# Transposing and summing two tiles at a time in the last stage of a decoder layer

### What is the reference?

```python
def _L0_ffn_ref(x, controller, f1, bias, f2):
    B, L, d = x.shape
    t = controller.shape[1]                       # 32 experts, groups of 32 tokens
    grouped = x.reshape(B, L // t, t, d)
    logits = jnp.einsum('bgtd,des->bgtes', grouped, controller)
    logits = logits + jnp.linspace(0.0, 1e-06, t, dtype=logits.dtype).reshape(t, 1, 1)
    perm = (logits == jnp.max(logits, axis=-3, keepdims=True)).astype(x.dtype)
    dispatched = jnp.einsum('bgtd,bgtes->bgesd', grouped, perm)
    inner = jax.nn.relu(jnp.einsum('bgesd,desf->bgesf', dispatched, f1) + bias)
    intermediate = jnp.einsum('bgesf,esfd->bgesd', inner, f2)
    out = jnp.einsum('bgesd,bgtes->bgtd', intermediate, perm)
    return out.reshape(B, L, d)
...
x = _layernorm(x + _L0_ffn_ref(x, ...), axis=-1)   # x: 16 x 256 x 256, float32
```

### What does the change do?

The loop of TensorE over the last stage takes steps of two tiles: the transposes of tiles n + 2 and n + 3, and then the sums of tiles n and n + 1. The number of instructions, the buffers, the waits inside both functions and the other engines' programs are unchanged.

```diff
             busy(5)
             unit_done(pe, NQ - 2)
             unit_done(pe, NQ - 1)
-            for n in range(-2, NT):
-                if n + 2 < NT:
-                    inter_transpose(n + 2)
-                if n >= 0:
-                    collect(n)
+            for n in range(-2, NT, 2):
+                for i in range(2):
+                    if n + 2 < NT:
+                        inter_transpose(n + 2 + i)
+                for i in range(2):
+                    if n >= 0:
+                        collect(n + i)
```

### Where does the old version spend its time?

One profiled execution on the slowest core, in us unless ns is written; L12 is line 12 of the kernel. 1 busy time (PEld: TensorE's weight loads), 2 busy tenths in 40 slices (PEclk: granted clock), 3 DMA queues, 4 the chain that ended last, 5 costly groups with the idle time before them and its releaser, 6 DMA issues.

```text
span 1389.8 us, 25203 instructions
## 1 busy us (share of the span) xinstructions
PE 1327.0 (95%) x9839; PEld 995.5 (72%) x9839; DVE 1122.6 (81%) x1627; ACT 719.0 (52%) x1377; POOL 727.0 (52%) x1009
## 2 busy tenths in 40 slices
PE   9856999999999999999999999999999999999898
PEld 4444868686868686868687868777878676867775
DVE  1459889898989898998898889898989986546567
ACT  1443565555555555555555555555555544336564
POOL 0543374747474746464646565656565646342434
PEclk9988999999999999999999999999999999999999
DMA  9462112222222222222223222212221216002412
GB/s 373 145 202 61 57 54 58 71 57 71 61 68 62 69 60 76 60 70 57 65 54 86 57 65 59 73 56 68 59 73 45 73 42 179 1 17 93 154 39 85
DMA packets 57548, 110.36 MB, mean 79 GB/s; under 512 B 9438, under 2 KB 38102, under 8 KB 56278
## 3 DMA queue, kind: packets, MB, share of 16 engines
q1 hardware_dynamic: 40342, 62.17, 14.7%
q0 software_dynamic: 14848, 41.96, 10.8%
q10 hardware_dynamic: 2240, 4.63, 0.9%
HBM read 98.50 MB, written 10.22 MB: 78 GB/s over the span
## 4 chain that ended last, share of the span: by engine, by line
PE 74%; DVE 13%; another core or an unknown queue 4%; POOL 3%; issue 3%; ACT 2%; DMA 1%; SPq 0%; POOLq 0%; ACTq 0%; DVEq 0%
PE side_bank L379 43%; PE score_bank L379 27%; DVE cand_val L1146 4%; DVE cand_idx L1149 4%; DVE x_sum L1172 2%; PE score_bank L748 2%; POOL exp L1397 1%; POOL v_rows L1369 1%; PE side_bank L748 1%; DVE den_recip L1197 1%; DVE top_weight L1168 1%; DVE dispatchedT L1307 1%; ACT exp L904 1%; DMA kT<-den_scratch 0%
## 5 line engine op out<-in xcount | busy, mean ns | idle before, releaser
L892 ACT COPY score_row<-score_bank 128x512 f32<-128x512 f32 x512 | 299.0, 591 | 112.9 <-PE score_bank L379 58.2
L1369 POOL DMA_INDIRECT v_rows<-in_V,top_idx x256 | 249.1, 973 | 130.3 <-issue 74.7
L1146 DVE MAX8 cand_val<-score_row 128x8 f32<-128x2048 f32 x128 | 291.7, 2279 | 30.1 <-ACT score_row L892 27.8
L1149 DVE FIND_INDEX8 cand_idx<-cand_val,score_row 128x8 uint32<-128x2048 f32 x128 | 292.5, 2285 | 0.0
L1397 POOL TENSOR_SCALAR exp<-exp,exp_bound 128x256 f32<-128x256 f32 x512 | 246.9, 498 | 85.6 <-ACT exp L904 84.0
L379 PE MATMUL score_bank<-keysT_hi,qT_hi 128*128 128x512 f32 x512 | 217.2, 424 | 20.6 <-ACT score_row L892 19.1
L379 PE MATMUL score_bank<-keysT_lo,qT_hi 128*128 128x512 f32 x512 | 205.2, 401 | 0.0
L379 PE MATMUL score_bank<-keysT_hi,qT_lo 128*128 128x512 f32 x512 | 204.7, 400 | 0.0
L904 ACT ACTIVATE exp<-side_bank 128x512 f32<-128x512 f32 x256 | 139.1, 595 | 94.4 <-PE side_bank L379 84.5
L379 PE MATMUL side_bank<-qT_heads,kT 64*128 64x256 f32 x1024 | 146.1, 404 | 3.4 <-ACT exp L904 3.4
L1172 DVE SCALAR_TENSOR_TENSOR x_sum<-v_rows,top_weight,x_sum 128x256 f32<-128x256 f32 x256 | 137.0, 535 | 9.4 <-DMA v_rows<-in_V,top_idx 0.3
(11 more groups left out here) (200 smaller groups left out, 2282.1 us busy)
## 6 DMA issues: line engine op xcount, KB each, us to landing
kT<-den_scratch SPq DMA_DIRECT2D x62, 256.0 KB
f_quads<-in_f POOLq DMA_DIRECT2D x32, 256.0 KB, 3.6
comp_then_wqkv_raw<-in_comp SPq DMA_DIRECT2D x6, 1024.0 KB, 18.0
xT_by_step<-in_xTs SPq DMA_DIRECT2D x4, 1024.0 KB, 8.6
keysT_raw<-in_KmT ACTq DMA_DIRECT2D x8, 512.0 KB, 10.6
xT_in<-in_xT SPq DMA_DIRECT2D x16, 256.0 KB
x_sum<-in_x SPq DMA_DIRECT2D x32, 128.0 KB, 2.0
ctxT_in<-in_ctxT SPq DMA_DIRECT2D x16, 256.0 KB
```

Of the source, the lines that this page charges most:

```text
L892: nc.scalar.copy(srow[n // PER % 2][:, i * CB:(i + 1) * CB], scb[n % 3]).then_inc(sem("score_evac"), 1)
L1146: own(nc.vector.max(cv[:, tile, cs], srow[g % 2][:, :]))
L1149: nc.vector.max_index(ci[:, tile, cs], cv[:, tile, cs], srow[g % 2][:, :]).then_inc(sem("cand_done"), 1)
L1369: pool.indirect_dma_start(out=vg[:, k, :], out_offset=None, in_=V_rows, in_offset=bass.IndirectOffsetOnAxis(ap=i8[:, tile, k:k + 1], axis=0))\
```

### How long did it take before?

| | |
|---|---|
| median of 3 runs | 1390.09 us (1389.33 to 1392.59) |
| profiled execution: time, span | 1391.58 us, 1389.8 us |
| granted TensorE clock, mean | 0.984 of full |
| PE busy, whole span | 1327.0 us (95%) |
| DVE busy, whole span | 1122.6 us (81%) |
| ACT busy, whole span | 719.0 us (52%) |
| last stage, 1328 to 1389.8 us | 32 tiles |
| 1340 to 1360 us: PE, DVE, ACT, POOL busy | 20.00, 15.56, 12.69, 10.34 us |
| granted clock, 1340 to 1375 us | 1.00 |

### What was predicted before the run?

TensorE was taken to set the last stage's time until the last sum; 3.74 us saved up to tile 28's sum plus 0.4 us in DVE's work behind it made 4.1 us, so 1386.0 us, range 1384.6 to 1388.9.

### Faster or slower?

About level: a run takes 0.38% less time than it did.

The changed kernel takes 1384.87 us (median of 8 runs, 1381.27 to 1385.65), the kernel before 1389.71 us (8 runs, 1386.37 to 1392.59). The ratio estimated from these runs is 0.9962, with a 95% interval from 0.9953 to 0.9972: 5.3 us less, between 3.9 and 6.5 us. It is not the quotient of the two medians, which are 4.8 us apart.

A forecast was written before the change was run, and what follows sets the result against it.

The forecast's parts named there:

- The main cause: Last stage, where TensorE sets the time: half of the changes between transposes and sums go, a pair taking 0.335 us less.
- The terms of the sum: Last stage: 3.74 us up to the sum of tile 28 and 0.4 us behind it, in all 4.1 us saved.
- a change into a sum: Start of the old stage: transposes take 0.955 us a tile, 1.16 to 1.17 when a sum follows; 0.21 us.
- a change back: End of the old stage: a second sum adds 0.43 us, against 0.57 us when transposes follow; 0.14 us.
- a pair of 3.125 us: Steady part, two tiles: 0.955 + 1.17 + 0.43 + 0.57 = 3.125 us instead of 3.46.
- the first sum 0.95 us later: Start of the stage: tile 3 is transposed before the first sum, which then starts at 1332.29.
- the sum of tile 28 3.74 us earlier: Fourteen pairs after the first sum: tile 28's sum starts at 1376.04, not at 1379.78.
- 0.4 us at VectorE's end: Behind tile 28's sum: DVE works back to back, 1.33 us a tile, without its 0.31 us wait before tile 29.
- ScalarE's copy: Steady pair: ACT's second copy waits for the first sum, ending about 0.8 us into the next transposes, before its sum.
- The strongest way to the slower side: Last stage: changes cost nothing, longer fill stays, each pair waits some 0.3 us: 1395 us; slower by over 0.3%: 0.05.
- longer fill: Start of the stage, in the slower-side case: the later first sum stays as a cost, giving 1390.9 us.
- the last one, from 4.1 us to a side of 0.3%: Whole kernel: saving just at 0.3% (4.17 us); 0.43 faster by more, 0.52 within, 0.05 slower by more.

### Why the saving was foreseen but not the side of 0.3%

**The main cause was right.** The kernel is faster because TensorE, which sets the time of the last stage, changes less often between transposes and sums. A pair of tiles takes 3.12 us in place of 3.46. Moving one single transpose between the two sums of a pair, so that the changes are back and all else stays, returned the pair to 3.46 us and the kernel to the time before (ratio 0.9998, 0.9988 to 1.0008). Pairs for half of the tiles gave 2.71 of the 4.20 us by which pairs throughout shorten the stage. Transposes three tiles ahead of the sums without pairs gave nothing: 1.73 us a tile, and a stage longer by 0.56 us.

**The terms of the sum held.** The prediction read a change into a sum as 0.21 us and a change back as 0.14 us from the two ends of the old stage, and from them a pair of 3.125 us; measured 3.12. It put the first sum 0.95 us later against the stage's start (measured 0.96), the sum of tile 28 3.74 us earlier (3.80), and 0.4 us at VectorE's end (0.40). It said that ScalarE's copy, held back by the pair's first sum, would still be in time, ending 0.8 us into the next transposes: it ends 0.83 us in. The stage saved 4.20 us where 4.1 were forecast.

**The strongest way to the slower side did not come about.** It had the changes cost nothing, and 0.3 us of waiting in each pair. Both parts fell: a pair saves 0.34 us of changes, and in the steady part TensorE waits for no copy and no sum. Its 1390.9 us for the longer fill alone is also not what its terms give: 1390.09 and 0.95 us are 1391.0 us. The run with transposes three tiles ahead shows that such a fill costs 0.56 us, since VectorE's work at the end gives 0.40 us back.

**The step that failed is the last one, from 4.1 us to a side of 0.3%.** The prediction set the stage's saving of 4.1 us against the bound of 0.3% (4.17 us) and gave the larger chance, 0.52, to a time within 0.3%, with 0.43 for more. Measured were 5.3 us (3.9 to 6.5), 0.38%. The time itself, 1386.0 us forecast and 1384.87 us measured, was inside the range, 0.3 us from its lower end. Two terms of the sum were off. The 3.74 us up to the sum of tile 28 measured 3.80 us: the stage saved 4.20 us by the trace, which lies 0.03 us on the other side of the bound. And the sum put the 1326 us ahead of the stage at no difference, while the difference of two measured times carries their scatter. The trace of the changed kernel starts its last stage 1.75 us earlier though nothing ahead of it differs; four programs equal up to there started it up to 2.7 us apart on one chip; and the kernel before, measured as if it were a change, came out at 0.9992 (0.9982 to 1.0001) of itself. That the 1.1 us between 4.20 and 5.3 us are such scatter fits all of this but is not shown: a second measurement of the changed kernel gave 0.9964 (0.9948 to 0.9980), which holds both.

The side itself is not settled either. The bound of 4.17 us lies inside the measured interval, and the plain medians are 4.8 us apart in the first measurement and 3.7 us, 0.27%, in the second. With chances of 0.43 and 0.52 and a saving just at the bound, the side that was measured is in good part luck.

**What makes a change costly.** The prediction read the cost and gave no cause. With the sum on all 128 columns of the array in one matmul, instead of four matmuls on groups of 32 columns each (it leaves out three of the four groups of the experts' output), the old order took 1.39 us a tile, 0.96 for the transposes and 0.43 for the sum, and the cost of changing was gone. So it is not any change from a transpose to a float32 matmul that costs; what costs here is one between the whole array and four narrow matmuls on column groups. The run changed the number and width of the weight loads together with the column groups, so which of the two it needs is not shown. In the trace the next transposes' weight loads start 0.22 us after the whole-array sum does, while it runs; after a sum on column groups they start 0.57 us after it, together with the transposes themselves. The Trainium skill (TensorE: Matmul & The Clock Gate, section Step-by-step: what each phase is for) says that weight loads are pulled ahead of running matmuls if their row groups do not conflict or they go to the background buffer. By that rule the trace of the whole-array sum agrees, with its 0.22 us; from a sum on column groups to transposes on the whole array no load was seen to be pulled ahead. No run here shows why.

### What carries over to other kernels?

When TensorE alternates between matmuls on the whole array and narrow matmuls on column groups, count the changes: here a change each way cost 0.34 us together, a fifth of a 1.73 us tile, and grouping two tiles halved the number of changes and gave back 0.34 us in every pair of tiles. Its price can be read beforehand from any place where two pieces of one kind happen to stand together, such as the start and the end of a loop. And where a forecast lies next to a bound, the scatter of the rest of the kernel decides the side: read the stage's saving from the trace, and expect the measured side to be nearly an even chance.

### What was not expected of the hardware?

- A single 128x128 transpose put between two sums on column groups costs some 0.45 us of TensorE's time: 0.31 us from its start to the next sum, and 0.14 us more for the sum ahead of it (0.57 in place of 0.43 us). In a row of its kind it costs 0.12 us.
- With the sum as one whole-array matmul the cost of changing was zero to within 0.01 us (1.39 us against 0.96 + 0.43), and such a sum costs as much in a row of sums, 0.43 us, as four matmuls on column groups.
- The last stage repeats to 0.01 us from one trace to another (59.29 and 59.29 us before, 55.09 and 55.10 us changed), while the stages ahead of it moved its start between 1319.5 and 1328.3 us.
